# Moving half of a dense layer and the row transposes into the first turns of an attention loop

## The chip, the cores and the metric

The kernel runs on one core of one Trainium2 chip. The metric is the device time of one execution in microseconds (us), as the median of several runs. One execution is also recorded by the hardware profiler, and everything below that speaks of engines, waits and stretches is read from that record.

## The reference, cut to what matters

Four residual layers follow one another on x, which has B = 8 sequences of 128 tokens and 512 features, all in float32. The first two are linear in x and the kernel joins them into one matrix M; what is left of the second layer beside it is a low-rank term per sequence (A, b) and a bias.

```
x = x + L0(x)     # weight quantized to a codebook, plus a low-rank delta
x = x + L1(x)     # dense 512x512, bias, one of 8 adapters of rank 16 per sequence
x = x + L2(x)     # attention: 32 query heads, 8 key heads, 512 cached keys + 128 new ones
x = x + L3(x)     # dense 512x512, bias, coeff * (x @ (2*mask - 1))
```

In L2 the queries and keys are RMS-normed and rotated: `t1*cos - t2*sin, t2*cos + t1*sin`, with angles `(seqlen + token) * inv_freq`. The kernel folds the norm weights into four tables qA, qB, kA, kB (cosine and sine times weight), each 8 x 128 values on every one of 128 partitions.

## The kernel before, in words

Every float32 product is made of three matrix products: each operand is split into a high part (H, rounded by a cast) and a low part (L, what the rounding left), and high x high, low x high and high x low are added up in PSUM (`passes`). The program has three blocks, one after the other. A block ends when all five engines, SyncE (SP) with its DMA queue among them, have issued what they have in it.

The first block ("prelude") makes M (512 x 512, in four row blocks), then x2 = the activations after two layers, kept transposed as `xTs` (features on partitions, tokens along the free axis). x2 is made in two halves `hf` of 512 tokens (sequences 0 to 3, and 4 to 7) and four blocks `o` of 128 features: `x2_main(hf, o)` is 12 matmuls of 128x512, `x2_low(hf, o)` three more that add the adapter, and ScalarE's `x2_block` adds the bias on the way from PSUM to `xTs`. `low(hf)` makes the adapter's low-rank product, which VectorE (`low_rows`) masks and splits. `turn_rows(b)` transposes x2 of sequence b by four matmuls against the identity, and ScalarE's `rows(b)` copies the result into `acc`, which collects the residual stream. Beside this, VectorE makes the rotation angles (`angle(0)` for the sine, `angle(1)` for the cosine, a chain of dependent operations on 128x512), ScalarE takes their sine, and GpSimd multiplies them by the norm weights (`tables`, L1055). Nine chunks of the attention weights (128x640 each) are loaded, rounded by ScalarE (`round_chunk`, L1115) and split by VectorE (`low_chunk`, L1308). The SP queue's order is written by hand: chunks 6 to 8 wait for `low_chunk` 0 to 2 to free their staging buffers, and only behind chunk 8 stand the 16 small DMAs that gather the cache pages of step 2 (`copy_pages(2, 2)`, issued at L85).

```
for m in range(6, LEAD):
    sp.wait_ge(c_lo, m - STAGES + 1)
    sp.dma_start(stage[m % STAGES], wall[m]).then_inc(c_in[m % STAGES], 16)
copy_pages(2, 2)
```

The second block is attention: 64 steps, one for each pair of key head and sequence, written as a software pipeline of turns -1 to 65. Turn n scores step n, projects queries, keys and values of step n+1, and multiplies the probabilities of step n-1 by the values; from turn 2 on it also projects the output of step n-2. The order of every engine's work in a turn is written by hand in `turn`, with flags for what the first and last turns leave out. The shape of a turn on TensorE (PE): `score(0)`, `project_kv`, `score(1)`, `score(2)`, `score(3)`, `project_q`, the value products, `turn_new_keys`, `turn_queries`, `turn_probs(n, p, 0)`. Between `project_q` and the next `score(0)` lies a chain: VectorE multiplies the queries by the tables (L477 to L481), GpSimd adds (L307), PE transposes (L597), ScalarE casts (kH at L383 and L385, qH at L387), VectorE subtracts (kL, qL). `score(h)` waits for the exponential of head h-2, whose scores stand in the same banks of PSUM. The third block is the last layer.

Of the kernel before, what the change touches and what calls it, by code (L numbers as in the profile page):

```python
# [90 lines left out]

def attention(nc, acc, xTs, qA, qB, kA, kB, ident, key_no, late_from, pages, wH, wL, wr, wall, kv_cache,
              gathered, pages_copied):
# [7 lines left out]
    with ctx:  # L101
# [14 lines left out]
        vH = [sbuf(f"vH{i}", [P, JT, P], F32R) for i in range(2)]  # L116
        vL = [sbuf(f"vL{i}", [P, JT, P], F32R) for i in range(2)]
# [24 lines left out]
        ptH = [sbuf(f"ptH{i}", [P, R * P], F32R) for i in range(3)]  # L142
        ptL = [sbuf(f"ptL{i}", [P, R * P], F32R) for i in range(3)]
        oH = sbuf("oH", [P, R * P], F32R)
        oL = sbuf("oL", [P, R * P], F32R)
# [18 lines left out]
        x_hi = sem("x_hi")  # L164

# [22 lines left out]

        def steps(engine, turn):
# [10 lines left out]
            turn(STEPS + 1, 1, True, False, False, False)  # L200

        block = ctx.enter_context(nc.Block())
# [117 lines left out]
        def _(act):  # L320
            A = nc.scalar
            def place_row(m, parity):


                hold(act, act_passed, q_done, m - 1)
                A.copy(xH[parity][:, :, :], xTs[:, :, bass.ds((m % B) * P, P)]).then_inc(x_hi, 1)

            def turn(n, p, outs, ends, works, begins):
# [18 lines left out]
                if begins and (not isinstance(m, int) or m + 1 < STEPS):  # L347
                    place_row(m + 1, p)
                if works:
                    soft(0)  # L350
                if ends:
                    prob_part(n - 1, 0)
                    prob_part(n - 1, 1)
                if begins:
# [7 lines left out]
                    A.activation(k_w[:, :], kv[q][:, 0, :], ACT.Square, accum_out=k_sum[:, :]).then_inc(k_sq, 1)  # L362
                if works:
                    soft(1)
                    if not isinstance(n, int) or n < STEPS - 2:
# [3 lines left out]
                        A.copy(wH[:, at], wr[:, :]).then_inc(w_hi, 1)  # L369
                if works:  # L370
                    soft(2)
                if ends:
                    prob_part(n - 1, 2)
                if works:
                    soft(3)
                if ends:
                    prob_part(n - 1, 3)
                    prob_part(n - 1, 4)
                if begins:
# [10 lines left out]
                    A.activation(p_q[:, :], p_q[:, :], ACT.Square).then_inc(q_sq, 1)  # L390
                if ends:
# [15 lines left out]
        def _(dve):  # L407
# [11 lines left out]
            def turn(n, p, outs, ends, works, begins):  # L419
# [28 lines left out]
                if begins and (not isinstance(m, int) or m + 1 < STEPS):  # L448
                    low_row(m + 1, p)
                if ends:  # L450
# [49 lines left out]
                if ends:  # L500
                    dve.wait_ge(o_hi, n)
                    rest(oL[:, :], p_o[:, :], oH[:, :]).then_inc(o_lo, 1)

# [4 lines left out]
        def _(pe):  # L508
            def turn(n, p, outs, ends, works, begins):
# [41 lines left out]

                def project_kv():
# [46 lines left out]

                if works:  # L600
                    score(0)
                if ends:
                    turn_probs(n - 1, q, 1)
                if begins:
                    project_kv()
                if outs:
# [3 lines left out]
                if outs:  # L610
                    project_out((2, 3))
                if works:
                    score(2)
                if ends:
# [3 lines left out]
                if begins:  # L618
                    project_q()
                if ends:  # L620
# [11 lines left out]
                if ends:  # L632
                    times_values(4)
                if works:
# [172 lines left out]
def program(nc, xT, seqlens, adapter, table, coeff, mask, codebook, w0, scale_log, loraA, loraBT,  # L807
# [26 lines left out]
    with outer:  # L834
# [14 lines left out]

        weights = ExitStack()  # L850
        wH = sbuf(weights, "wH", [P, 2 * REGION], F32R)
# [5 lines left out]
        with prep:  # L857
# [7 lines left out]
            MH = sbuf(c, "MH", [P, C, D], F32R)  # L865
            ML = sbuf(c, "ML", [P, C, D], F32R)
            aH = sbuf(c, "aH", [P, C, P], F32R)
            aL = sbuf(c, "aL", [P, C, P], F32R)
            bH = sbuf(c, "bH", [P, D], F32R)
            bL = sbuf(c, "bL", [P, D], F32R)  # L870
            AH = sbuf(c, "AH", [P, C, P], F32R)
            AL = sbuf(c, "AL", [P, C, P], F32R)
            loH = [sbuf(c, "loH", [P, HALF_TOKENS], F32R), RH[:, 0, :]]
            loL = [sbuf(c, "loL", [P, HALF_TOKENS], F32R), RL[:, 0, :]]
            trig = sbuf(c, "trig", [P, 2, D])
# [18 lines left out]
            bi1 = sbuf(c, "bi1", [P, C])  # L894
# [16 lines left out]
            spare = slice(REGION + CHUNK, REGION + CHUNK + C * B * P)  # L911
            xH = wH[:, spare].rearrange("p (c t) -> p c t", c=C)
            xL = wL[:, spare].rearrange("p (c t) -> p c t", c=C)
# [9 lines left out]
            pT = [psum(c, f"p_rows{i}", [P, D]) for i in range(2)]  # L923
# [8 lines left out]
             low_done, low_f, low_hi, low_lo, x2_done, x2_out, turned, row_out, trig_in, trig_out, neg_ok, pages_ok,  # L932
# [4 lines left out]
                "low_lo", "x2_done", "x2_out", "turned", "row_out", "trig_in", "trig_out", "neg_ok", "pages_ok", "c_hi",  # L937
# [58 lines left out]
            def _(pool):  # L996
# [51 lines left out]
                rest(bL[:, :], b_raw, bH[:, :]).then_inc(ab_lo, 1)  # L1048

                sn, cs = (trig[:, i, :].rearrange("p (b f) -> p b f", b=B) for i in range(2))  # L1050

                def tables(A_t, B_t, nw, neg):
                    for o, trig_of, w in ((A_t[:, :, 0:64], cs, nw[:, 0:64]), (A_t[:, :, 64:P], cs, nw[:, 64:P]),
                                          (B_t[:, :, 0:64], sn, neg), (B_t[:, :, 64:P], sn, nw[:, 0:64])):
                        Gp.tensor_tensor(o, trig_of, w.rearrange("p (o f) -> p o f", o=1).broadcast_to([P, B, 64]),  # L1055
                                         ALU.mult)

                pool.wait_ge(neg_ok, 2)
                pool.wait_ge(trig_out, 2)
                pool.wait_ge(ab_lo, 2)  # L1060
                tables(qA, qB, nwq, nn[:, 0, :])
                tables(kA, kB, nwk, nn[:, 1, :])

            @block.scalar
            def _(act):
# [37 lines left out]
                def round_ab():  # L1103
                    act.wait_ge(in_ab, 32)
                    A.copy(aH[:, :, :], a_raw).then_inc(ab_hi, 1)
                    A.copy(bH[:, :], b_raw).then_inc(ab_hi, 1)

                def round_x(hf):
                    act.wait_ge(in_x[hf], 16)
                    A.copy(xH[:, :, half(hf)], xTs[:, :, half(hf)]).then_inc(x_hi, 1)  # L1110
# [37 lines left out]
                for i in range(C):  # L1148
                    act.wait_ge(m_done, i + 1)
                    A.copy(MH[:, i, :], pM[i][:, :]).then_inc(m_hi, 1)  # L1150
                act.wait_ge(a_done, 1)
                A.copy(AH[:, :, :], pA[:, :].rearrange("p (c r) -> p c r", c=C)).then_inc(a_hi, 1)

                def low_row(hf):
                    act.wait_ge(low_f, hf + 1)
                    A.copy(loH[hf][:, :], lo_f[hf]).then_inc(low_hi, 1)
# [5 lines left out]
                def rows(b):  # L1162
                    act.wait_ge(turned, b + 1)
                    A.copy(acc[:, b, :], pT[b % 2][:, :]).then_inc(row_out, 1)

                act.wait_ge(in_idx, IDX)
                low_row(0)
                round_chunk(0)
                low_row(1)
                x2_block(0, 0)  # L1170
                act.wait_ge(trig_in, 1)
                A.activation(trig[:, 0, :], trig[:, 0, :], ACT.Sin).then_inc(trig_out, 1)
                act.wait_ge(trig_in, 2)
                A.activation(trig[:, 1, :], trig[:, 1, :], ACT.Sin).then_inc(trig_out, 1)
                round_chunk(1)
                round_chunk(2)
                x2_block(0, 1)
                round_chunk(3)
                x2_block(0, 2)
                round_chunk(4)  # L1180
                round_chunk(5)
                x2_block(0, 3)
                round_chunk(6)
                x2_block(1, 0)
                round_chunk(7)
                rows(0)
                rows(1)
                x2_block(1, 1)
                round_chunk(8)
                rows(2)  # L1190
                rows(3)
                x2_block(1, 2)
                x2_block(1, 3)
                for b in range(4, B):
                    rows(b)

            @block.tensor
            def _(pe):
# [43 lines left out]
                def low(hf):  # L1242
# [4 lines left out]
                    passes(nc, pL[:, :], [(AH[:, i, :], AL[:, i, :], xH[:, i, half(hf)], xL[:, i, half(hf)])  # L1247
                                          for i in range(C)]).then_inc(low_done, 1)

                def x2_main(hf, o):  # L1250
# [3 lines left out]
                    else:  # L1254
                        pe.wait_ge(x2_out, o + 1)
                    s = block_of(o)
                    for i in range(C):
                        matmul(nc, pM[o][:, :], MH[:, i, s], xH[:, i, half(hf)], i == 0, False)
                        matmul(nc, pM[o][:, :], ML[:, i, s], xH[:, i, half(hf)], False, False)
                        matmul(nc, pM[o][:, :], MH[:, i, s], xL[:, i, half(hf)], False, False)  # L1260

                def x2_low(hf, o):
                    s = block_of(o)
                    pe.wait_ge(low_lo, hf + 1)
                    matmul(nc, pM[o][:, :], bH[:, s], loH[hf][:, :], False, False)
                    matmul(nc, pM[o][:, :], bL[:, s], loH[hf][:, :], False, False)
                    matmul(nc, pM[o][:, :], bH[:, s], loL[hf][:, :], False, True).then_inc(x2_done, 1)
# [4 lines left out]

                def turn_rows(b):
                    pe.wait_ge(x2_out, (b // 4 + 1) * C)
                    wait(pe, row_out, b - 1)
                    for o in range(C):
# [244 lines left out]
```

## Time and profile before

| what | value |
|---|---|
| median of 3 runs | 1262.81 us (1260.76 to 1263.02) |
| the profiled execution's own time | 1259.08 us |
| its span, first to last instruction | 1257.3 us |
| PE busy in the span | 1213.2 us (96%) |
| VectorE (DVE) / ScalarE (ACT) / GpSimd (POOL) busy | 980.9 / 788.6 / 843.7 us |
| mean granted TensorE clock | 0.990 |

"Busy" is the time in which an engine had an instruction under way; matmuls are pipelined, and their ends are modelled, so that a row of matmuls is better read by the distance of their starts. "PEclk" is the clock that TensorE was granted, as a share of 2.4 GHz. A bracket at the end of a row of the timeline is the idle time of the engine ahead of that row, and what ended it.

### The profile page before, as it was taken

The page shows a single profiled execution, that of the slowest core. Times are in us where ns is not written, and L with a number is a line of the kernel's source. Part 1 is how long each engine was busy: PE and PEld are TensorE (multiplying, and loading weights), DVE is VectorE, ACT ScalarE, POOL GpSimd, SP SyncE. Part 2 cuts the span into 40 slices and gives each one's busy share as a digit, 9 for nine tenths or more (in the row PEclk, how much of TensorE's full clock was granted, in tenths as well). Part 3 has the DMA queues.
Part 4 walks back from the last instruction along what each step waited for, and adds up shares of the span by engine and source line. Part 5 has one row for each costly group of instructions (what it writes and reads, how often), then busy time and mean ns, then how long its engine had stood idle before and what let it go on. Part 6 is the DMA issues. An engine that isn't in the chain of part 4 may idle for free. (4 is left out here: it accounts for less than half of the span.)

```text
span 1257.3 us, 30751 instructions
## 1 busy us (share of the span) xinstructions
PE 1213.2 (96%) x6928; PEld 1046.4 (83%) x6928; DVE 980.9 (78%) x2195; ACT 788.6 (63%) x1647; POOL 843.7 (67%) x1268
## 2 busy tenths in 40 slices
PE   5897899999999999999999999999999999999988
PEld 3775788888888888888888888888888888888767
DVE  7583788888888888888888888888888888888733
ACT  5344666666666666666666666666666666666544
POOL 5044777777777777777777777777777777777511
PEclk9998999999999999999999999999999999999999
DMA  6113233333233333323333332233333223332045
GB/s 207 55 43 84 71 86 84 86 84 81 68 84 85 85 84 85 85 66 82 84 86 85 85 84 69 78 85 84 85 85 85 71 76 85 84 86 53 1 149 194
DMA packets 234855, 106.62 MB, mean 85 GB/s; under 512 B 152657, under 2 KB 218450, under 8 KB 234706
## 3 DMA queue, kind: packets, MB, share of 16 engines
q1 hardware_dynamic: 233680, 106.20, 32.4%
q10 hardware_dynamic: 1154, 0.18, 0.1%
q8 instruction: 9, 0.15, 0.1%
q14 instruction: 12, 0.10, 0.0%
HBM read 104.20 MB, written 35.65 MB: 111 GB/s over the span
## 5 line engine op out<-in xcount | busy, mean ns | idle before, releaser
L343 ACT ACTIVATE prob<-scores,bias,q_inv 128x640 f32<-128x640 f32 x256 | 227.2, 888 | 297.1 <-DVE bias L438 297.1
L412 DVE TENSOR_TENSOR ptL<-turned,ptH 128x512 fp32r<-128x512 f32 x320 | 221.1, 692 | 104.4 <-ACT ptH L336 101.5
L432 DVE CUSTOM_DVE_ANT_0 scores<-scores,late 128x640 f32<-128x640 f32 x256 | 211.8, 827 | 45.6 <-PE scores L62 36.6
L260 POOL TENSOR_SCALAR prob<-prob,den_inv 128x640 f32<-128x640 f32 x256 | 206.6, 808 | 17.4 <-DVE den_inv L443 17.4
L336 ACT CAST ptH<-turned 128x512 fp32r<-128x512 f32 x320 | 179.5, 584 | 25.8 <-PE turned L538 25.8
L538 PE MATMUL turned<-ident,prob 128*128 128x128 f32 x1280 | 192.2, 273 | 0.1
L538 PEld LDWEIGHTS turned<-ident,prob 128*128 128x128 f32 x1280 | 159.8, 141 | 27.6 <-DVE ptL L412 0.4
L62 PE MATMUL p_q<-wH,xH 128*128 (+1 forms) x512 | 178.5, 349 | 2.8 <-DVE xL L412 2.3
L62 PE MATMUL scores<-kH,qH 128*128 128x320 f32 x512 | 170.6, 333 | 3.7 <-ACT prob L343 2.6
L62 PE MATMUL p_q<-wH,xL 128*128 (+1 forms) x512 | 173.3, 339 | 0.0
L62 PE MATMUL p_q<-wL,xH 128*128 (+1 forms) x512 | 173.3, 338 | 0.0
L62 PE MATMUL scores<-kL,qH 128*128 128x320 f32 x512 | 158.9, 310 | 0.0
L62 PE MATMUL scores<-kH,qL 128*128 128x320 f32 x512 | 158.5, 310 | 0.0
L62 PE MATMUL p_o<-ptH,vH 128*128 128x512 f32 x320 | 147.6, 461 | 2.5 <-DVE ptL L412 1.9
L62 PE MATMUL p_o<-ptH,vL 128*128 128x512 f32 x320 | 126.5, 395 | 0.0
L62 PE MATMUL p_o<-ptL,vH 128*128 128x512 f32 x320 | 126.3, 395 | 0.0
L307 POOL TENSOR_TENSOR q_u<-q_u,q_w 128x512 f32<-128x512 f32 x64 | 83.6, 1306 | 54.2 <-DVE q_u L481 54.2
L62 PEld LDWEIGHTS scores<-kH,qH 128*128 128x128 f32 x512 | 97.0, 190 | 21.2 <-issue 10.6
L313 POOL TENSOR_SCALAR q_mean<-q_sums 128x4 f32<-128x4 f32 x64 | 12.4, 194 | 146.2 <-DVE q_sums L498 146.2
L62 PEld LDWEIGHTS p_q<-wH,xH 128*128 128x128 f32 x512 | 97.7, 191 | 11.4 <-DVE xL L412 2.5
L62 PEld LDWEIGHTS p_q<-wL,xH 128*128 128x128 f32 x512 | 97.6, 191 | 10.4
L62 PEld LDWEIGHTS p_q<-wH,xL 128*128 128x128 f32 x512 | 97.8, 191 | 8.2
(232 smaller groups left out, 2908.0 us busy)
## 6 DMA issues: line engine op xcount, KB each, us to landing
gathered<-in_kv_cache SPq DMA_DIRECT2D x1024, 32.0 KB, 2.1
wr<-in_wall SPq DMA_DIRECT2D x64, 320.0 KB, 3.3
k_raw<-gathered SPq DMA_DIRECT2D x64, 256.0 KB, 3.6
v_raw<-gathered SPq DMA_DIRECT2D x64, 256.0 KB, 4.0
raw_mask<-in_mask SPq DMA_DIRECT2D x8, 1024.0 KB, 5.6
xTs<-in_xT SPq DMA_DIRECT2D x2, 1024.0 KB, 11.3
out<-y SPq DMA_DIRECT2D x8, 256.0 KB, 2.1
r_raw<-in_wall SPq DMA_DIRECT2D x5, 320.0 KB, 2.9
```

Of the source, the lines that this page charges most:

```text
L62: return nc.tensor.matmul(o, l, r, start=start, stop=stop)
L260: done = Gp.tensor_scalar(prob[p][:, h, :], prob[p][:, h, :], den_inv[p][:, h:h + 1], 1.0, ALU.mult, ALU.mult)
L307: Gp.tensor_tensor(q_u[:, :, :], q_u[:, :, :], q_w[:, :, :], ALU.add).then_inc(q_ready, 1)
L313: Gp.tensor_scalar(q_mean[:, :], q_sums[:, :], 1.0, P * EPS, ALU.mult, ALU.add).then_inc(q_mean_ok, 1)
L336: A.copy(ptH[j % 3][:, :], turned[BANK[j]][:, :]).then_inc(pt_hi, 1)
L343: A.activation(prob[p][:, h, :].rearrange("p (a k) -> p a k", a=2), scores[h % 2][:, :, 0:HALF], ACT.Exp, bias=bias[p][:, h:h + 1], scale= ...
L412: return V.tensor_tensor(o, full, high.bitcast(FP32), ALU.subtract)
L432: V.tensor_tensor_reduce(out=s, in0=s, in1=late[:, :, :], scale=1.0, scalar=LOWEST, op0=ALU.subtract, op1=ALU.max, accum_out=row_max[:, h: ...
L538: last = nc.tensor.transpose(turned[BANK[j]][:, h * P:(h + 1) * P], prob[buffer][:, h, j * P:(j + 1) * P], ident[:, :])
```

## The change

1. x2 of the second half of the tokens (`x2(1, o)`, 60 matmuls) leaves the prelude. The four blocks stand now in attention's turns: blocks 0 and 1 in turn -1, blocks 2 and 3 in turn 0. ScalarE's four `x2_block` go with them.
2. All eight row transposes leave the prelude: rows 0 to 3 at the start of turn -1 (copied to `acc` by VectorE), rows 4 to 7 in turn 1, each between two pieces of PE's work (copied by ScalarE).
3. The angles stand directly behind the splitting of M on VectorE, ahead of AL; ScalarE's two sines stand around the cast of A.
4. The rotation tables are made by VectorE, behind `low_rows(0)` and `low_rows(1)`, and no longer by GpSimd.
5. So that the operands live long enough, M's tiles become attention's ptH, ptL, oH and oL, and some other buffers share memory. The operations on them are the same.

```
+                if is_turn(n, -1):
+                    for b in range(4):
+                        turn_row(b)
...
                 if works:
                     score(0)
+                if is_turn(n, 1):
+                    turn_row(4)
...
+                if is_turn(n, 0):
+                    x2(2)
+                if is_turn(n, 1):
+                    turn_row(6)
                 if works:
                     score(2)
+                if is_turn(n, 1):
+                    turn_row(7)
...
                 if begins:
                     project_q()
+                if is_turn(n, -1):
+                    x2(0)
+                if is_turn(n, 0):
+                    x2(3)
...
+                if is_turn(n, -1):
+                    x2(1)
```

```
+                def turn_row(b):
+                    if b == 4:
+                        pe.wait_ge(x2_out, C)
+                    if b >= 4:
+                        wait(pe, row_out, b)
+                    for o in range(C):
+                        last = nc.tensor.transpose(row_at[b][:, o * P:(o + 1) * P], xTs[:, o, b * P:(b + 1) * P],
+                                                   ident[:, :])
+                    last.then_inc(row_turned, 1)
```

```
+                angle(1, 0.25, float(np.float32(np.pi / 2)))
+                dve.wait_ge(a_hi, 1)
+                rest(AL[:, :, :], pA[:, :].rearrange("p (c r) -> p c r", c=C), AH[:, :, :]).then_inc(a_lo, 1)
+                low_chunk(0)
+                low_chunk(1)
+                low_rows(0)
+                dve.wait_ge(neg_ok, 2)
+                dve.wait_ge(trig_out, 2)
+                tables(qA, qB, nwq, nn[:, 0, :])
+                low_chunk(2)
+                low_rows(1)
+                tables(kA, kB, nwk, nn[:, 1, :])
+                for m in range(3, LEAD):
                     low_chunk(m)
```

The first place is VectorE in the prelude, behind the four subtractions that make ML. Before, it went on with AL, the masked low-rank rows (W from pL) and only then the angles (qA and trig):

```order
L1308 TENSOR_TENSOR ML<-pM,MH 128x512 [waits m_hi] x4
L1308 TENSOR_TENSOR AL<-pA,AH 128x512 [waits a_hi]
L1427 TENSOR_TENSOR W<-pL,sel 128x512 [waits low_done]
L1308 TENSOR_TENSOR loL<-W,loH 128x512 [waits low_hi]
L1439 TENSOR_TENSOR qA<-invs,pos 128x512
L1410 TENSOR_SCALAR qA<-qA 128x512 [waits dv]
L1411 TENSOR_SCALAR qA<-qA 128x512 [waits dv]
L1412 TENSOR_SCALAR qA<-qA 128x512 [waits dv]
L1414 SCALAR_TENSOR_TENSOR trig<-qA 128x512 [waits dv]
L1414 SCALAR_TENSOR_TENSOR trig<-qA,trig 128x512 [waits dv] x2
L1417 TENSOR_SCALAR trig<-trig 128x512 [waits dv]
```

Now, from the last operations of the second angle on (the angles' space is a part of acc, and A's low part is called aL):

```order
L1464 SCALAR_TENSOR_TENSOR acc<-qA,acc 128x512 [waits dv] x2
L1466 TENSOR_SCALAR acc<-acc 128x512 [waits dv]
L1467 TENSOR_SCALAR acc<-acc 128x512 [waits dv]
L1358 TENSOR_TENSOR aL<-pA,aH 128x512 [waits a_hi]
L1358 TENSOR_TENSOR wL<-wr,wH 128x640 [waits c_hi]
L1358 TENSOR_TENSOR wL<-r_raw,wH 128x640 [waits c_hi]
L1474 TENSOR_TENSOR W<-pL,sel 128x512 [waits low_done]
L1358 TENSOR_TENSOR RL<-W,RH 128x512 [waits low_hi]
L1488 TENSOR_TENSOR qA<-acc,nwq 128x8x64 [waits trig_out,neg_ok]
L1488 TENSOR_TENSOR qA<-acc,nwq 128x8x64
L1488 TENSOR_TENSOR qB<-acc,nn 128x8x64
L1488 TENSOR_TENSOR qB<-acc,nwq 128x8x64
```

The angles moved ahead of aL, two of the weight chunks (wL) moved ahead of the low-rank rows, and the third chunk stands behind four table operations.

The second place is ScalarE from the end of attention's turn -1 to the end of turn 0. Before (late is the key mask, prob the exponentials, kH and qH the operands of the next scores):

```order
L390 ACTIVATE p_q<-p_q 128x512 [waits q_parts]
L398 ACTIVATE late<-key_no,late_from 128x640
L326 CAST xH<-xTs 128x512 [waits q_done]
L343 ACTIVATE prob,den<-scores,bias,q_inv 128x640 [waits bias_ok]
L359 COPY kv<-p_q 128x256 [waits k_added,kv_done]
L362 ACTIVATE k_w,k_sum<-kv 128x128 [waits kv_copied,k_mean_ok]
L343 ACTIVATE prob,den<-scores,bias,q_inv 128x640 [waits bias_ok]
L369 CAST wH<-wr 128x640 [waits w_in]
L343 ACTIVATE prob,den<-scores,bias,q_inv 128x640 [waits bias_ok] x2
L383 CAST kH<-k_raw 128x512 [waits scored,kv_in1]
L385 CAST kH<-scores 128x128 [waits k_turned]
L387 CAST qH<-turned 128x512 [waits q_turned]
```

Now, from the mask of turn -1 on:

```order
L448 ACTIVATE late<-key_no,late_from 128x640
L360 CAST xH<-xTs 128x512 [waits q_done]
L349 ACTIVATE xTs<-turned,bi 128x512 [waits x2_sum]
L377 ACTIVATE prob,den<-scores,bias,q_inv 128x640 [waits bias_ok]
L397 COPY kv<-p_q 128x256 [waits k_added,kv_done]
L400 ACTIVATE k_w,k_sum<-kv 128x128 [waits kv_copied,k_mean_ok]
L377 ACTIVATE prob,den<-scores,bias,q_inv 128x640 [waits bias_ok]
L409 CAST wH<-wr 128x640 [waits w_in]
L349 ACTIVATE xTs<-p_o,bi 128x512 [waits x2_sum]
L377 ACTIVATE prob,den<-scores,bias,q_inv 128x640 [waits bias_ok] x2
L349 ACTIVATE xTs<-p_o,bi 128x512 [waits x2_sum]
L431 CAST kH<-k_raw 128x512 [waits scored,kv_in1]
```

Three writes of xTs (L349) have come in, one of them directly ahead of the cast of kH; a fourth stands ahead of late.

The third place is ScalarE in turn 1, now (acc from p_o is the copy of a row):

```order
L377 ACTIVATE prob,den<-scores,bias,q_inv 128x640 [waits bias_ok]
L354 COPY acc<-p_o 128x512 [waits row_turned]
L370 CAST MH<-turned 128x512 [waits prob_turned] x2
L397 COPY kv<-p_q 128x256 [waits k_added,v_lo,kv_done]
L400 ACTIVATE k_w,k_sum<-kv 128x128 [waits kv_copied,k_mean_ok]
L354 COPY acc<-p_o 128x512 [waits row_turned]
L377 ACTIVATE prob,den<-scores,bias,q_inv 128x640 [waits bias_ok]
L409 CAST wH<-wr 128x640 [waits w_in]
L354 COPY acc<-p_o 128x512 [waits row_turned]
L377 ACTIVATE prob,den<-scores,bias,q_inv 128x640 [waits bias_ok]
L354 COPY acc<-p_o 128x512 [waits row_turned]
L370 CAST MH<-turned 128x512 [waits prob_turned]
```

The four copies (L354) are new; the rest stands in the order that it had.

## Rows read from the trace of the kernel before

**Rows 1.** Busy time by stage: length, PE, PEld, DVE, ACT, POOL (instructions), clock, DMA:

```profile
83.00:101.00 18.00, 14.48 (x77) 11.72 (x77) 12.40 (x11) 10.18 (x18) 10.92 (x6) 1.00 0.22 64
101.10:113.80 12.70, 6.99 (x30) 5.38 (x30) 3.90 (x9) 5.25 (x11) 4.29 (x9) 0.81 0.60 128
113.80:130.70 16.90, 12.35 (x58) 10.87 (x58) 9.22 (x26) 8.19 (x19) 13.06 (x19) 0.80 0.32 75
130.70:147.40 16.70, 15.41 (x90) 13.59 (x88) 12.54 (x31) 10.65 (x25) 12.67 (x19) 0.93 0.33 82
147.40:164.20 16.80, 16.80 (x100) 14.71 (x100) 13.98 (x32) 10.99 (x25) 12.60 (x19) 1.00 0.33 82
```

**Rows 2.** Timeline, the prelude's end and attention's first instruction:

```profile
99.76 1.08 ACT L1164 COPY acc<-p_rows 128x512 f32<-128x512 f32 x2 [0.32 <-PE p_rows L1277]
101.11 0.62 ACT L326 CAST xH<-xTs 128x512 fp32r<-128x512 f32 x1 [0.28 <-PEq L857]
```

**Rows 3.** Timeline of SP's queue, the prelude's last DMAs:

```profile
81.85 2.16 SPq L992 DMA_DIRECT2D r_raw<-in_wall  x2
85.22 11.77 SPq L85 DMA_DIRECT2D gathered<-in_kv_cache  x16
```

**Rows 4.** Timeline of VectorE in the prelude, from ML on:

```profile
50.40 2.47 DVE L1308 TENSOR_TENSOR ML<-pM,MH 128x512 fp32r<-128x512 f32 x4
60.56 0.69 DVE L1308 TENSOR_TENSOR AL<-pA,AH 128x512 fp32r<-128x512 f32 x1 [7.68 <-ACT AH L1152]
...
67.99 0.69 DVE L1439 TENSOR_TENSOR qA<-invs,pos 128x512 f32<-128x512 f32 x1
...
72.27 0.43 DVE L1417 TENSOR_SCALAR trig<-trig 128x512 f32<-128x512 f32 x1
...
78.96 0.82 DVE L1308 TENSOR_TENSOR wL<-wr,wH 128x640 fp32r<-128x640 f32 x1
80.36 5.10 DVE L1308 TENSOR_TENSOR wL<-r_raw,wH 128x640 fp32r<-128x640 f32 x3 [0.58 <-ACT wH L1115]
```

**Rows 5.** Groups by line and shape, GpSimd from 60 to 101:

```profile
L1055 POOL TENSOR_TENSOR kA<-trig,nwk 128x512 f32<-128x512 f32 x2 | 3.7, 1866 | 0.0
```

**Rows 6.** Timeline of ScalarE in the prelude:

```profile
59.94 0.59 ACT L1152 CAST AH<-pA 128x512 fp32r<-128x512 f32 x1 [9.92 <-PE pA L62]
...
74.56 1.28 ACT L1172 ACT_TABLE_LOAD   x1
75.86 0.63 ACT L1172 ACTIVATE trig<-trig 128x512 f32<-128x512 f32 x1
```

**Rows 7.** Timeline of PE, from the low-rank product to the first half's end:

```profile
61.31 0.80 PE L62 MATMUL pL<-wH,AH 128*128 128x512 f32 x1 [1.40 <-DVE AL L1308]
...
65.75 0.39 PE L62 MATMUL pM<-wH,MH 128*128 128x512 f32 x1
...
79.12 0.39 PE L62 MATMUL pM<-loL,bH 128*128 128x512 f32 x1
```

**Rows 8.** Timeline of PE in attention, end of turn -1:

```profile
112.06 0.73 PE L597 MATMUL turned<-ident,q_u 128*128 128x128 f32 x4 [2.50 <-POOL q_u L307]
113.79 0.63 PE L62 MATMUL scores<-kH,qH 128*128 128x320 f32 x1 [1.00 <-DVE qL L412]
...
119.41 0.31 PE L62 MATMUL scores<-kL,qH 128*128 128x320 f32 x1
```

**Rows 9.** Timeline of PE, end of turn 0:

```profile
129.03 0.66 PE L597 MATMUL turned<-ident,q_u 128*128 128x128 f32 x4 [3.12 <-POOL q_u L307]
...
130.69 0.64 PE L62 MATMUL scores<-kH,qH 128*128 128x320 f32 x1
```

**Rows 10.** Timeline of ScalarE, end of turn 0:

```profile
126.06 0.61 ACT L383 CAST kH<-k_raw 128x512 fp32r<-128x512 f32 x1
126.56 0.27 ACT L385 CAST kH<-scores 128x128 fp32r<-128x128 f32 x1
129.73 0.59 ACT L387 CAST qH<-turned 128x512 fp32r<-128x512 f32 x1 [2.90 <-PE turned L597]
```

**Rows 11.** Timeline of ScalarE and PE in turn 1:

```profile
137.21 0.89 ACT L343 ACTIVATE prob<-scores,bias,q_inv 128x640 f32<-128x640 f32 x1 [0.49 <-DVE bias L438]
...
138.09 0.71 ACT L369 CAST wH<-wr 128x640 fp32r<-128x640 f32 x1
...
138.24 0.42 PE L62 MATMUL scores<-kH,qH 128*128 128x320 f32 x1 [1.29 <-ACT prob L343]
```

More of the change, by code:

```diff
@@ L89, in page_copier, with __init__, main, low @@
     return copy_pages
+class Dense:
+    def __init__(self, MH, ML, bH, bL, xH, xL, loH, loL, bias):
+        self.MH, self.ML, self.bH, self.bL = MH, ML, bH, bL
+        self.xH, self.xL, self.loH, self.loL, self.bias = xH, xL, loH, loL, bias
+    def main(self, nc, o, out):
+        s = slice(o * P, (o + 1) * P)
+        for i in range(C):
+            matmul(nc, out, self.MH[i][:, s], self.xH[:, i, :], i == 0, False)
+            matmul(nc, out, self.ML[i][:, s], self.xH[:, i, :], False, False)
+            matmul(nc, out, self.MH[i][:, s], self.xL[:, i, :], False, False)
+    def low(self, nc, o, out):
+        s = slice(o * P, (o + 1) * P)
+        matmul(nc, out, self.bH[:, s], self.loH, False, False)
+        matmul(nc, out, self.bL[:, s], self.loH, False, False)
+        return matmul(nc, out, self.bH[:, s], self.loL, False, True)
 def attention(nc, acc, xTs, qA, qB, kA, kB, ident, key_no, late_from, pages, wH, wL, wr, wall, kv_cache,
-              gathered, pages_copied):
+              gathered, pages_copied, dense, vH1, vL1):
     ctx = ExitStack()
@@ L140, in attention @@
         den_inv = [sbuf(f"den_inv{i}", [P, R]) for i in range(2)]
[L142 to L145, printed above, removed]
+        ptH, oH = dense.MH[0:3], dense.MH[3]
+        ptL, oL = dense.ML[0:3], dense.ML[3]
         table_out = sbuf("table_out", [P, 1])
@@ L187, in hold, with is_turn @@
             engine.sem_inc(passed, 1)
+        def is_turn(n, which):
+            return isinstance(n, int) and n == which
         def steps(engine, turn):
@@ L321, in _, with x2_block, copy_row @@
             A = nc.scalar
+            def x2_block(o):
+                act.wait_ge(x2_done, o + 1)
+                A.activation(xTs[:, o, HALF_TOKENS:2 * HALF_TOKENS], x2_at[o], ACT.Identity, bias=dense.bias[:, o:o + 1]
+                             ).then_inc(x2_out, 1)
+            def copy_row(b):
+                act.wait_ge(row_turned, b + 1)
+                A.copy(acc[:, b, :], row_at[b]).then_inc(row_out, 1)
             def place_row(m, parity):
@@ L1047, in _ @@
                 rest(aL[:, :, :], a_raw, aH[:, :, :]).then_inc(ab_lo, 1)
[L1048 to L1062, printed above, removed]
+                rest(bL, b_raw, bH).then_inc(ab_lo, 1)
             @block.scalar
@@ L1253, in x2_main @@
                         pe.wait_ge(x_lo, 1)
[L1254 to L1260, printed above, removed]
+                    dense[hf].main(nc, o, pM[o][:, :])
                 def x2_low(hf, o):
-                    s = block_of(o)
                     pe.wait_ge(low_lo, hf + 1)
-                    matmul(nc, pM[o][:, :], bH[:, s], loH[hf][:, :], False, False)
-                    matmul(nc, pM[o][:, :], bL[:, s], loH[hf][:, :], False, False)
-                    matmul(nc, pM[o][:, :], bH[:, s], loL[hf][:, :], False, True).then_inc(x2_done, 1)
+                    dense[hf].low(nc, o, pM[o][:, :]).then_inc(x2_done, 1)
                 def x2(hf, o):
@@ L1271, in x2 @@
                     x2_low(hf, o)
[L1273 to L1276, printed above, removed]
-                        last = nc.tensor.transpose(pT[b % 2][:, block_of(o)], xTs[:, o, b * P:(b + 1) * P], ident[:, :])
-                    last.then_inc(turned, 1)
                 x2_main(0, 0)
```

163 lines of the change are left out of this document (91 added, 72 removed).

## The prediction

> **What bounds the kernel now.** I read the busy time by stage first. From turn 2 on PE has no idle time at all, 16.80 of 16.80 us; in the three stages ahead of it it has: 5.7 us of 12.70 in turn -1, 4.5 us of 16.90 in turn 0, 1.3 us of 16.70 in turn 1, and its granted clock there is 0.81, 0.80 and 0.93 against 1.00 (distances below tell which matmuls ran at which level) [rows 1]. So whatever is late at the start of turn 2 stays late to the end, and a turn saved or filled before it counts in full. Next the end of the prelude: the last thing is ScalarE's copy of the rows, over at 100.84, and attention starts at 101.1 [rows 2]. That is PE's own tail: x2's second half and the transposes take the stage from 83 to 101. Then what else must be over before attention may start: SP's queue requests the last weight chunk at 84.0, starts to issue the 16 gathers at 85.22 and is done at 96.99 [rows 3]. That is only 3.9 us ahead of the end, so it is the next bound, and it is released by VectorE's third `low_chunk`.
>
> **What is removed from the prelude.** 60 matmuls and 32 transposes from PE, eight copies and four `x2_block` from ScalarE, eight table products from GpSimd. PE's first half ends with the matmul at 79.12 [rows 7].
>
> **The angles ahead of AL.** VectorE is idle for 7.68 us behind ML, from 52.9 to 60.56 [rows 4]. The first angle runs from 67.99 to 72.70, 4.7 us [rows 4]; the second has no first product (0.69) and one operation more (0.43), so 4.45. Together 9.15 us from 52.9: they end at 62.0. AL, which started at 60.56, starts at 62.0: 1.45 us late, and PE's low-rank product with it, from 61.31 [rows 7] to 62.75. ScalarE's first sine with its table load (1.28 + 0.63 [rows 6]) fits between 57.5 and the cast of A at 59.94. PE is idle 1.45 us longer, and as before starts at half speed.
>
> **SP's queue.** The low-rank product lasts until 65.75 in the old trace [rows 7], so 67.3 now (half a microsecond either way for the clock). By then VectorE has done chunks 0 and 1 (0.82 each [rows 4]), whose casts follow the second sine at 62.7. Then `low_rows(0)` with ScalarE's cast between, 2.1 us as in the old trace (low-rank product over at 65.9, the angle's first product at 67.99 [rows 4, 7]): 69.6. Four table products on VectorE at 0.69 each, the price of the same kind of product of two 128x512 operands, one of them broadcast [rows 4]: 72.3. Chunk 2: 73.1. The trace has no table product on VectorE; the bounds are 0.43 (the cheapest 128x512 operation [rows 4]) and 1.87 (GpSimd's, while VectorE worked too [rows 5]), so 71.3 to 77.8; I take 0.69, as the operands have the same shape and nothing else runs on GpSimd. SP then requests chunk 8, needs the same 1.2 us to the first gather, from 84.0 to 85.22, and 11.77 us for the 16 [rows 3]: 74.7, 86.4. The others are earlier: PE's first half ends at 79.5 + 1.45 = 81.0, ScalarE 0.8 later; VectorE has `low_rows(1)` and four products until 77.9, six chunks at 0.82 until 82.8 (the three of 1.7 us each [rows 4] ran beside GpSimd, as did its own at 1.87 [rows 5]), and 0.9 of small operations: 83.7. So SP's gathers end the prelude, and attention starts at 86.6 instead of 101.1: **gain 14.5 us**.
>
> **Turn -1.** Counted from its start. Rows 0 to 3 are 16 transposes; four take 0.73 us in a row that starts at half speed [rows 8], so up to 2.9 us where PE waited 1.4 us for xL anyway. PE leaves the low clock so much earlier, so the key projection ends at about the old time. VectorE's four copies out of PSUM (0.43 to 0.69 each, at most 2.8) lie in its idle time: it is busy 3.90 of 12.70 us [rows 1]. x2(0) is 15 matmuls at 0.227 (60 matmuls from 65.75 to 79.12 [rows 7]): 3.4 us, where PE waited 2.50 us for GpSimd's query sum and 0.3 for the key [rows 8]. It ends with that sum. x2(1), another 3.4, then lies partly in the chain to `score(0)`, which was 1.0 us of idle and 0.7 of transposes [rows 8]: behind the transposes at 11.6, it ends at 15.05, where `score(0)` stood at 12.7. **Cost 2.4 us.**
>
> **Turn 0.** PE now comes from 3.4 us and more of dense work, so `score(0)` to `score(1)` take 3.25 us at full speed instead of 5.8 (113.79 to about 119.6 [rows 8]): -2.55. x2(2): +3.4. It covers the wait for head 1's exponential, 1.3 of idle and 0.15: -1.45. x2(3), 3.4, lies in the 3.12 us wait for the query sum and its surroundings [rows 9]: 0. But ScalarE's `x2_block(3)` is put ahead of the cast of kH: it waits for x2(3), takes 0.69, and only behind it come 0.61, 0.27 and 0.59 [rows 10] and VectorE's two subtractions. From the query transposes to the next `score(0)` it was 1.66 us [rows 9]; now 2.75: +1.1. **Cost 0.5 us.**
>
> **Turn 1.** Four row transposes cost PE 0.35 to 0.73 each. They share one bank (p_o), so each waits for the copy before it, and copy 6 stands behind the exponential of head 1 and the weight cast: those end at 138.7, so copy 6 (0.54, half of [rows 2]) ends at 139.3 without any other delay. Copies 4 and 5 have by then moved the exponential by 0.6 or more. Row 7, 0.35, and `turn_probs(2)`, 0.35, come ahead of `score(3)`, which started at 138.24 [rows 11]; now about 2.4 later, and 0.4 more for a half-speed stretch that starts later. **Cost 2.8 us.** The bounds: 0.3 (1.6 of transposes less the 1.29 idle [rows 11]) and 4.5 (each of four handshakes adds 1.1).
>
> **The sum.** -14.5 + 2.4 + 0.5 + 2.8 = -8.8 us. The profiled execution's 1259.08 becomes 1250.3. The runs' median stood 3.7 above the profiled one, so 1262.81 becomes 1254.0. That is 0.7% faster.
>
> **The clock, row and rule.** Half-speed stretches stand behind PE's idle times of 1.40, 2.50 and 3.12 us, and none behind 1.29 [rows 7 to 9, 11]. The gap that I leave ahead of turn 1 is 1.6 us, so the sum pays for one. The Trainium skill, TensorE: Matmul & The Clock Gate, HAM oscillation, has it that TensorE falls back when it waits and pays the climb again each time, and stays up where it is kept fed. By a strict reading of that for the filled ramp the fall ahead of turn 1 is gone, and the time would be the third rival's.
>
> **The rivals.**
> - *The ramp is dearer.* ScalarE's in-order queue waits in front of each moved write; if two more of them stall the exponentials by 2 us each, the ramp costs 9 to 11 and the net is 4: 1259. For it: ScalarE is both writer and consumer of every handshake. Against: it is busy 8.19 of 16.90 us [rows 1].
> - *The gathers don't come forward.* If VectorE's third chunk waits (tables at 1.87, or the low-rank product at half speed throughout), the prelude ends 5 to 8 us later: 1260 to 1262, no change.
> - *The clock stays up in turn 1*: 1.3 us at full speed is won and x2(1) hides better; with gathers 1 us earlier the net is -11.5: 1251.
> - *Nothing of the moved work is hidden.* 60 matmuls are 13.6 us, 32 transposes 2.8 at full speed, three handshakes 1.1 each: 19.7. If PE's waits in turns -1 to 1 simply stand again behind the inserted work (because what it waits for is made by queues that the work holds up), that is 19.7 - 14.5 = 5 us slower: 1268. It decides from the point where less than 5.2 us of the 11.5 us of idle [rows 1] is filled. Against: the longest waits, 2.50 and 3.12, are for GpSimd, whose input does not depend on x2.
>
> **How the numbers follow.** Forecast (net 6 to 11) 0.62; dearer ramp (2.5 to 6) 0.15; clock and earlier gathers (over 11) 0.10; late gathers, within 2.5 us, 0.07; nothing hidden 0.06. About 0.2%, 2.5 us, is what a measurement of this kernel can tell from no change. Faster 0.87, same 0.07, slower 0.06. Ends: from the bounds of turn 1 and of the tables, 1250 below; the dearer ramp above, 1259.5.
>
> **What would show it.** Attention's first cast at 86 to 87 with SP's last gather just ahead of it; AL at 62.0; table products of 0.69 and chunks of 0.82 on VectorE; `score(0)` of turn 0 15 us after the start, of turn 1 32.3, of turn 2 52 (46.3 before). The forecast is wrong if the gathers end past 90, or if turn 2 starts more than 56 us after attention's start.

## The result and the profile after

The changed kernel took 1250.18 us (median of 4 runs, 1249.28 to 1250.70) against 1261.78 us (4 runs, 1259.75 to 1263.02): ratio 0.9909, 95% interval 0.9892 to 0.9926, 11.6 us faster. Forecast were 1254.0 us and 8.8 us faster, with a range of 1250.0 to 1259.5; the measured time lies at its lower end. The profiled executions (the records) stand 8.9 us apart, 1250.18 (span 1248.4) against 1259.08.

Busy time by stage after the change, columns as in [rows 1]. The stages are the gap ahead of attention and turns -1, 0 and 1:

```profile
83.00:87.17 4.17, 0.00 (x0) 0.00 (x0) 0.16 (x2) 0.00 (x0) 0.00 (x0) 0.57 0.14 42
87.17:102.80 15.63, 15.12 (x75) 13.24 (x76) 7.38 (x14) 7.07 (x14) 5.36 (x11) 0.90 0.49 114
102.80:119.90 17.10, 15.70 (x88) 13.69 (x86) 8.34 (x24) 8.82 (x20) 11.30 (x18) 1.00 0.27 66
119.90:139.20 19.30, 16.61 (x105) 14.32 (x105) 12.83 (x31) 12.80 (x28) 12.79 (x19) 1.00 0.31 74
```

PE's idle time in turn -1 fell from 5.7 to 0.5 us and in turn 0 from 4.5 to 1.4; in turn 1 it rose from 1.3 to 2.7. Ahead of them stands a new hole in which no compute engine works. SP's queue, against [rows 3], tells why:

```profile
65.03 0.34 SPq L1093 DMA_DIRECT2D wr<-in_wall  x1
65.77 7.76 SPq L1093 DMA_DIRECT2D r_raw<-in_wall  x2
74.75 11.77 SPq L85 DMA_DIRECT2D gathered<-in_kv_cache  x16
87.17 0.40 SPq L238 DMA_DIRECT2D k_raw<-gathered  x1
```

The 16 gathers start at 74.75 (74.7 was forecast) and end at 86.52, and attention's first DMA stands behind them. VectorE, against [rows 4], released them:

```profile
51.41 2.48 DVE L1358 TENSOR_TENSOR ML<-pM,MH 128x512 fp32r<-128x512 f32 x4
...
62.78 0.68 DVE L1358 TENSOR_TENSOR aL<-pA,aH 128x512 fp32r<-128x512 f32 x1
...
67.96 0.69 DVE L1474 TENSOR_TENSOR W<-pL,sel 128x512 f32<-128x512 f32 x1 [2.22 <-PE pL L62]
...
69.95 1.29 DVE L1488 TENSOR_TENSOR qA<-acc,nwq 128x512 f32<-128x512 f32 x2
...
72.36 0.82 DVE L1358 TENSOR_TENSOR wL<-r_raw,wH 128x640 fp32r<-128x640 f32 x1
...
83.17 0.06 DVE L1513 MEMSET minus_one<- 128x1 f32 x1
```

The first row shows a trap: ML started 1.0 us later than in [rows 4], ahead of anything the change touches. So the stages are counted from that row in all records below. In attention, PE, with the rows that answer to [rows 8, 9, 11]:

```profile
87.21 2.79 PE L621 MATMUL scores<-ident,xTs 128*128 128x128 f32 x12 [5.69 <-PEq L961]
...
90.46 0.37 PE L62 MATMUL p_q<-wH,xH 128*128 128x256 f32 x1
...
102.83 0.30 PE L62 MATMUL scores<-kH,qH 128*128 128x320 f32 x1
...
119.93 0.41 PE L62 MATMUL scores<-kH,qH 128*128 128x320 f32 x1 [1.43 <-DVE qL L462]
...
124.16 0.66 PE L621 MATMUL p_o<-ident,xTs 128*128 128x128 f32 x4 [0.78 <-ACT acc L354]
...
126.37 0.66 PE L621 MATMUL p_o<-ident,xTs 128*128 128x128 f32 x4 [0.68 <-ACT acc L354]
...
129.12 0.66 PE L621 MATMUL p_o<-ident,xTs 128*128 128x128 f32 x4 [1.21 <-ACT acc L354]
...
139.12 0.41 PE L62 MATMUL scores<-kH,qH 128*128 128x320 f32 x1
```

The rows of `score(0)` at 102.83, 119.93 and 139.12 bound the turns. The three waits in turn 1, 2.67 us, are all for ScalarE's copy of the row before.

Where the 8.9 us of the records lie, before against after (us):

| stretch | before | after | difference | forecast |
|---|---|---|---|---|
| first 50 us, to ML | 50.40 | 51.41 | +1.0 | 0 |
| ML to attention's start | 50.70 | 35.76 | -14.9 | -14.5 |
| turn -1 | 12.69 | 15.66 | +3.0 | +2.4 |
| turn 0 | 16.90 | 17.10 | +0.2 | +0.5 |
| turn 1 | 16.75 | 19.19 | +2.4 | +2.8 |
| turns 2 to 62 | 1031.28 | 1029.74 | -1.5 | 0 |
| turn 63 to the end | 78.58 | 79.54 | +1.0 | 0 |

### The profile page after: what moved, and what is told of

It reads as the page before. It is cut to its first block and busy times, and to the rows that moved or that the text cites. A ratio compares the mean times of both kernels' runs of the same rounds, so it can differ in the third digit from the quotient of the medians.

```text
span 1248.4 us, 30748 instructions
## 1 busy us (share of the span) xinstructions
PE 1208.4 (97%) x6928; PEld 1044.5 (84%) x6928; DVE 981.1 (79%) x2207; ACT 786.5 (63%) x1643; POOL 829.1 (66%) x1260
## 5 line engine op out<-in xcount | busy, mean ns | idle before, releaser
L462 DVE TENSOR_TENSOR ML<-turned,MH 128x512 fp32r<-128x512 f32 x320 | 220.9, 691 | 103.9 <-ACT MH L370 101.3
L285 POOL TENSOR_SCALAR prob<-prob,den_inv 128x640 f32<-128x640 f32 x256 | 206.3, 806 | 19.0 <-DVE den_inv L493 17.1
L370 ACT CAST MH<-turned 128x512 fp32r<-128x512 f32 x320 | 179.5, 583 | 25.0 <-PE turned L595 24.8
L62 PE MATMUL p_o<-MH,vH 128*128 128x512 f32 x320 | 147.3, 460 | 2.4 <-DVE ML L462 1.9
L62 PE MATMUL p_o<-ML,vH 128*128 128x512 f32 x320 | 126.1, 394 | 0.0
L62 PE MATMUL p_o<-MH,vL 128*128 128x512 f32 x320 | 126.0, 394 | 0.0
L62 PE MATMUL p_o<-wH,MH 128*128 (+1 forms) x268 | 106.2, 396 | 1.5 <-DVE ML L462 1.4
L62 PE MATMUL p_o<-wH,ML 128*128 (+1 forms) x268 | 105.8, 395 | 0.0
```

The lines of the kernel that those rows point to most:

```text
L62: return nc.tensor.matmul(o, l, r, start=start, stop=stop)
L285: done = Gp.tensor_scalar(prob[p][:, h, :], prob[p][:, h, :], den_inv[p][:, h:h + 1], 1.0, ALU.mult, ALU.mult)
L370: A.copy(ptH[j % 3][:, :], turned[BANK[j]][:, :]).then_inc(pt_hi, 1)
L462: return V.tensor_tensor(o, full, high.bitcast(FP32), ALU.subtract)
```

## The experiments

Ratios are to the kernel before, run on the same chip, with 95% intervals. All stages come from the records.

**The prelude's edits alone.** The kernel before with VectorE's and ScalarE's new order, tables on VectorE, and nothing moved into attention.

```
-                low_rows(0)
                 do(V.tensor_tensor(fr3, ...
                 angle(0, 0.0, 0.0)
+                angle(1, 0.25, float(np.float32(np.pi / 2)))
...
+                low_chunk(0)
+                low_chunk(1)
+                low_rows(0)
...
+                tables(qA, qB, nwq, nn[:, 0, :])
+                low_chunk(2)
```

> The kernel before with parts 3 and 4 of the change alone: angles directly behind ML, tables by VectorE; x2's second half and all transposes stay in the prelude. My theory: SP's gathers come forward by 10 us but bound nothing, since PE's tail still ends the prelude, and AL is 1.5 to 2.2 us late, so 1.5 to 2 us slower than before: ratio 1.001 to 1.002. Rival, that earlier angles and VectorE's tables are themselves worth time (weight chunks at 0.82 instead of 1.8 us): 3 us or more faster, ratio 0.997 or less.

Measured: 1261.43 us, ratio 1.0002 (0.9993 to 1.0012), no change. Its record shows both halves of the theory's first sentence: gathers from 73.83, 11 us earlier than in [rows 3], and attention at 100.3 all the same.

AL on VectorE's timeline (start, length, engine, line):

```profile
61.80 0.68 DVE L1303 TENSOR_TENSOR AL<-pA,AH 128x512 fp32r<-128x512 f32 x1
```

The gathers on SP's queue in the same record:

```profile
73.83 11.77 SPq L85 DMA_DIRECT2D gathered<-in_kv_cache  x16
```

And the first row transposes on PE's timeline, with no wait behind the row:

```profile
83.87 1.03 PE L1272 MATMUL p_rows<-ident,xTs 128*128 128x128 f32 x8
```

AL is 1.2 us late, counted from ML (11.37 against 10.16). The loss that I expected from it did not come: the first transposes, at 83.87, don't wait, where before they waited 1.72 us for ScalarE's write of xTs, which had stood behind chunk casts. From ML to attention it is 49.86 us, 0.8 less than before, and turn 0 is 0.8 shorter too; but turns 2 to 62 (1032.3 us) and the end (79.8 us) are 1.0 and 1.2 us longer than in the record of before. So these edits are worth nothing alone in the runs; they only clear the way for what is moved.

**The tables back on GpSimd**, the rest changed. The two `tables` calls go from VectorE's list to GpSimd's, as before the change.

> The changed kernel with the eight table products back on GpSimd. My theory: the third weight chunk on VectorE no longer stands behind four products (2.4 us), but chunks 0 to 2 take 1.7 instead of 0.82 us beside GpSimd, so SP's gathers start 1 to 1.5 us earlier and attention with them, ratio to the changed kernel 0.999. Rival, that VectorE's tables are what brings the gathers forward: 3 us or more slower than the changed kernel, ratio to before 0.993 or more.

Measured: 1251.64 us, ratio 0.9927 (0.9910 to 0.9943); the interval overlaps the changed kernel's. From ML to attention it is 36.06 us against 35.76, so neither expectation came out. VectorE's timeline has the low-rank rows W and the third chunk:

```profile
70.38 0.69 DVE L1488 TENSOR_TENSOR W<-pL,sel 128x512 f32<-128x512 f32 x1 [1.60 <-PE pL L62]
...
72.89 1.92 DVE L1372 TENSOR_TENSOR wL<-r_raw,wH 128x640 fp32r<-128x640 f32 x1
```

From W's start to the third chunk's end it is 4.43 us here and 5.22 in the changed kernel (67.96 to 73.18): 0.8 less, although the first three chunks cost 1.45 to 1.92 us beside GpSimd instead of 0.82. But W starts 17.64 us behind ML, 1.1 later than in the changed kernel, because TensorE ran all of the low-rank product at half speed: from its first matmul to the first one of x2 it took 5.28 us against 4.24. So the gathers start 23.64 us behind ML instead of 23.34, and the record hides a gain of up to 0.8 us ahead of attention. Turn -1 took 16.83 us against 15.66. That is the clock as well, and not the tables. The stage from attention's start to the query projection, first in the changed kernel and then here (columns as in [rows 1]):

```profile
87.17:92.60 5.43, 4.92 (x28) 4.75 (x29) 3.43 (x6) 3.01 (x6) 0.10 (x1) 0.70 0.89 172
88.80:95.40 6.60, 6.10 (x29) 5.93 (x29) 3.78 (x6) 3.01 (x6) 0.10 (x1) 0.56 0.89 191
```

The granted clock was 0.70 and 0.56, and the rest of the turn is 10.23 us in both. What the place of the tables is worth at one and the same clock, no run shows.

**x2's second half in one piece** at the start of turn -1, and ScalarE's four `x2_block` in one piece with it.

```
+                    for o in range(4):
+                        x2(o)
                     for b in range(4):
                         turn_row(b)
...
-                if is_turn(n, 0):
-                    x2(2)
```

> The changed kernel with all four blocks of x2's second half back to back at the start of attention's turn -1, ahead of the row transposes; same work, but in none of PE's waits. My theory, that the gain is work lying in waits: turn -1 is 13.6 us longer less the 3 us it cost in the changed kernel, plus 1.7 for half speed, turn 0 stays at about 17, so 11 to 13 us slower than the changed kernel, about the time before, ratio 1.000 to 1.002. Rival, that the place does not matter because PE's total work is the same: ratio as the changed kernel, 0.991.

Measured: 1263.25 us, ratio 1.0020 (1.0010 to 1.0030): slower than before. Turn -1 took 27.96 us and PE's waits were back in it and in turn 0, as in [rows 8, 9]. PE's timeline has them:

```profile
111.34 0.66 PE L665 MATMUL turned<-ident,q_u 128*128 128x128 f32 x4 [2.52 <-POOL q_u L332]
...
128.36 0.66 PE L665 MATMUL turned<-ident,q_u 128*128 128x128 f32 x4 [3.11 <-POOL q_u L332]
```

From ML to turn 2 it is 99.45 us against 87.71 changed and 97.04 before. The same work in the same block is 11.7 us dearer for standing outside the waits. So the shorter prelude alone gains nothing: the gain needs the moved work to lie in PE's waits. It is also the rival "nothing hidden" made real.

**The kernel before, a second time.**

> The kernel before, unchanged, for a second record of it: its profiled execution took 1259.08 us where the runs took 1259.75 to 1263.02. My theory: the difference between executions lies in the stretches at half clock in the prelude's tail and turns -1 to 1, 1 to 3 us, and the length from turn 2 on agrees within 0.5 us. Rival: it is spread over all turns, or lies in the loads of the first 50 us.

Measured: 1260.64 us, 1.56 more than its first record. My theory fell and the rival's second half holds: ML starts at 51.78 instead of 50.40, 1.4 us of the difference, and from ML to turn 2 the two agree (97.16 and 97.04 us), as do turns 2 to 62 (1031.41 and 1031.28).

**The changed kernel again, and two of its costs taken away.** The changed kernel on another chip:

> The changed kernel as it is, on the same chip as the three that follow, to compare them with it. Ratio to before 0.991 to 0.992. In its record, attention should start 35.5 to 36 us after VectorE's first ML, and turns 0, 1 and 2 should start 15.7, 32.8 and 52.0 us after attention, whatever the first 50 us take.

Measured: 1249.06 us, ratio 0.9908 (0.9893 to 0.9923). Attention 35.80 us behind ML, turns 0, 1 and 2 at 15.7, 32.8 and 52.0 us.

Gathers first:

```
                 copy_pages(1, 1)
+                copy_pages(2, 2)
                 for m in range(6, LEAD):
                     sp.wait_ge(c_lo, m - STAGES + 1)
                     sp.dma_start(stage[m % STAGES], wall[m]).then_inc(c_in[m % STAGES], 16)
-                copy_pages(2, 2)
```

> The changed kernel with SP's 16 gathers of step 2 issued ahead of the requests of weight chunks 6 to 8, directly behind the gathers of step 1. My theory, that the gathers behind the third low_chunk end the prelude: attention then starts when VectorE's last small operation is over, 3.3 to 3.8 us earlier (32 to 32.5 us behind ML instead of 35.8), ratio to the changed kernel 0.997. Rival, that something else ends the prelude at nearly the same time, or the chunks come late: within 1 us of the changed kernel.

Measured: 1248.19 us, ratio 0.9905 (0.9890 to 0.9920). SP's queue in its record, with attention's first DMA in the last row:

```profile
73.79 0.57 SPq L1094 DMA_DIRECT2D wr<-in_wall  x1
74.41 0.90 SPq L1094 DMA_DIRECT2D r_raw<-in_wall  x2
84.08 0.40 SPq L238 DMA_DIRECT2D k_raw<-gathered  x1
```

VectorE's last operation of the prelude and its first of attention:

```profile
83.52 0.06 DVE L1513 MEMSET minus_one<- 128x1 f32 x1
84.74 0.69 DVE L462 TENSOR_TENSOR xL<-xTs,xH 128x512 fp32r<-128x512 f32 x1 [1.16 <-ACT xH L360]
```

Attention starts 32.53 us behind ML, 3.3 less, and 0.5 us behind VectorE's last operation: the gathers were the end of the prelude. The span is 3.1 us shorter (1244.9 against 1248.0), but the runs' median only 0.9. So the runs alone did not show the 3.3 to 3.8 us that I expected, and it was run again:

> The kernel with the gathers first once more. Its record has attention 3.25 us earlier than the changed kernel and a span 3.1 us shorter, but its runs' median only 0.9 us. What is open: whether the runs hide the gain in the spread of the first 50 us or take it back. If hidden, ratio to before 0.988 to 0.989 and a record that again starts attention 32.5 us behind ML; if taken back, 0.991 as the changed kernel.

Measured: 1244.87 us, ratio 0.9882 (0.9867 to 0.9898), attention 31.32 us behind ML. Of the 1.2 us between the two records, most comes from the clock: the first matmuls behind ML wait 2.24 us in both, and then run at half speed in the first record and at full in the second. The gain is in both records; of the runs, only the second show it, and their interval still touches the changed kernel's (0.9893 to 0.9923).

Rows 4 to 7 one place earlier:

```
+                if is_turn(n, 1):
+                    turn_row(4)
                 if works:
                     score(0)
                 if is_turn(n, 1):
-                    turn_row(4)
+                    turn_row(5)
```

> The changed kernel with rows 4 to 7 of turn 1 moved one place earlier: row 4 ahead of score(0), row 5 behind it, row 6 behind score(1), row 7 behind score(2), copies ahead of exponential 0, behind it, ahead of exponential 1, behind exponential 2. My theory, that turn 1's 2.4 us is PE waiting three times for ScalarE's copy out of the one bank (2.67 us in all): the waits go, a wait for exponential 1 of up to 1.3 us comes back, turn 1 is 17.0 to 17.8 us instead of 19.2, ratio to the changed kernel 0.9985. Rival, that the turn is longer because of ScalarE's four copies themselves: turn 1 stays at 19 or more.

> The kernel with rows 4 to 7 one place earlier once more, for the same question: turn 1 was 16.6 instead of 19.2 us in its record, the runs' median 0.9 us above the changed kernel. If the spread of the first 50 us hides it, ratio to before 0.989 and turn 1 at 16.6 again; if it is taken back, 0.991.

Measured: 1249.99 us, ratio 0.9910 (0.9895 to 0.9925), and again 1248.75 us, 0.9900 (0.9886 to 0.9915). Turn 1 took 16.60 us in both records, 2.6 less; of PE's waits for copies one is left (the second row on PE's timeline of the first record):

```profile
117.50 0.41 PE L62 MATMUL scores<-kH,qH 128*128 128x320 f32 x1 [0.98 <-DVE qL L462]
...
119.24 0.66 PE L621 MATMUL p_o<-ident,xTs 128*128 128x128 f32 x4 [0.60 <-ACT acc L354]
...
134.10 0.41 PE L62 MATMUL scores<-kH,qH 128*128 128x320 f32 x1
```

The four copies are still there, so it was the waits and not ScalarE's work; row 4 now lies in PE's wait ahead of `score(0)`, and turn 0 is no longer for it (17.1 us). But half of it was given back: from turn 63 to the end both records have 80.9 us against 79.5. The edit alone does not bring that, as the next kernel has it too, and its end took 79.4 us. What differs is the granted clock (the last share ahead of the DMA columns). From turn 63 to the end, the first record here and then the next kernel's:

```profile
1163.51:1244.38 80.87, 70.02 (x320) 55.67 (x318) 32.36 (x58) 36.37 (x47) 17.29 (x18) 0.94 0.41 134
1159.18:1238.59 79.41, 67.35 (x320) 53.62 (x318) 32.54 (x58) 35.98 (x47) 17.33 (x18) 0.98 0.41 136
```

The same 320 matmuls kept PE busy 2.7 us longer at a granted clock of 0.94 than at 0.98. Why it was lower in these two records was not tried. The runs agree with a gain of half of the 2.6 us, or with none.

**Both edits, and one more.**

> Both of the edits above in one kernel. If the two costs are independent, 4.8 to 6 us faster than the changed kernel, ratio to before 0.987 to 0.988. If the earlier start only moves the wait into turn -1 (pages not yet loaded, or a longer stretch at half clock), less than 4 us.

Measured: 1243.06 us, ratio 0.9870 (0.9853 to 0.9886), 6.0 us below the changed kernel on the same chip, at the upper end of what was expected; the interval lies clear of the changed kernel's. Attention 31.36 us behind ML, turn 1 16.60 us, turn 63 to the end 79.4. Turn -1 was 14.14 instead of 15.66 us, since PE started attention at full speed (last section). So of what the record gained, 1.5 us are the clock's and not the edits'.

Then the write of x2's last block behind the cast of the cached keys (it leaves its place behind `soft(3)`):

```
                     A.copy(kH[:, 0:CACHE], k_raw[q][:, :]).then_inc(cache_hi, 1)
+                    if is_turn(n, 0):
+                        x2_block(3)
```

> Both edits of the faster kernel (gathers first, rows early), and ScalarE's write of x2's last block moved from ahead of the cast of the cached keys (kH from k_raw) to behind it. My theory, that this write stands in the chain at the end of turn 0: turn 0, 17.1 us long, becomes 0.4 to 0.7 us shorter, ratio to before 0.9865. Rival, that the chain is set by the queries and VectorE: turn 0 stays within 0.1 us.

Measured: 1241.13 us, ratio 0.9854 (0.9839 to 0.9870), the fastest kernel here; its interval overlaps that of the one without this edit. Turn 0 took 16.43 instead of 17.11 us. The write on ScalarE's timeline, and turn 1's `score(0)` on PE's, which had waited 0.98 us:

```profile
110.32 0.69 ACT L349 ACTIVATE xTs<-p_o,bi 128x512 f32<-128x512 f32 x1 [1.90 <-PE p_o L62]
...
112.03 0.41 PE L62 MATMUL scores<-kH,qH 128*128 128x320 f32 x1
```

The wait is gone, and the turn is 0.7 us shorter, the length of the write. So it did stand in that chain, at its full price.

## Why the prediction was right, and where its sizes were off

- *SP's gathers end the prelude*: right, and the largest term. 14.9 us counted from ML, 14.5 forecast. The angles lie in VectorE's hole, table products took 0.65 to 0.69 us, chunks 0.82. That the gathers start at 74.75 where 74.7 was forecast is luck: ML was 1.0 us late, and the way from ML to the gathers was 23.34 us where the forecast has 24.3 (74.7 less 50.4). It also missed 0.65 us between SP's last gather and the first instruction (0.2 assumed).
- *Turn -1*: mechanism right, 0.6 us too cheap. The row transposes took 3.25 us at half speed (87.21 to 90.46) where I had taken 2.9 as the upper end and counted them as wholly repaid. The query projection starts 5.43 us behind attention's start (92.60); before it was 4.80 (105.90).
- *Turn 0*: +0.2 for +0.5. The full-speed start, the covered waits and the extra chain through `x2_block(3)` are all in the records; the last was shown by moving it (-0.7). From the query transposes to `score(0)` it took 2.47 us (117.46 to 119.93), where 2.75 was forecast.
- *Turn 1*: +2.4 for +2.8, and that this is close is in part luck. The handshake on one bank was right and shown: `score(3)` starts 10.03 us behind `score(0)`, and the forecast has it at 9.95 (7.55 in [rows 9, 11], and 2.4). But the forecast kept the half-speed stretch at the turn's start and added 0.4 to it. It did not happen in the changed kernel's two records: TensorE stayed at 2.4 GHz over a 1.43 us gap. The key projection's first matmul on PE's timeline, before and after:

```profile
133.08 0.36 PE L62 MATMUL p_q<-wH,xH 128*128 128x256 f32 x1
...
121.70 0.36 PE L62 MATMUL p_q<-wH,xH 128*128 128x256 f32 x1
```

  It stood 2.39 us behind `score(0)`, and now 1.77, of which 0.44 are row 4's transposes. So the full speed won 1.1 us, and the moved rows cost 3.5 us where 2.4 was forecast: two misses that offset each other. In the step of the clock the third rival's mechanism was the better one. The rule named there (Trainium skill, TensorE: Matmul & The Clock Gate, HAM oscillation) agrees with the trace in this place in so far as TensorE, fed with the moved work, stayed up: the granted clock was 1.00 in turns 0 and 1, where it had been 0.80 and 0.93.
- *What was not in the sum*: ML 1.0 late, 61 steady turns 0.025 us shorter each (-1.5), the end 1.0 longer, and the profiled execution of before, which was a quick one: 1259.08, below the other four runs. Most of the end's 1.0 is the clock: 13.1 us behind turn 63's start PE comes out of a wait of 1.92 us before and 1.91 after, and in the 12 us around that point (1190.7 to 1202.7 and 1180.9 to 1192.9) the granted clock was 1.00 before and 0.86 after. The stages of the sum came to -9.3 where it has -8.8, and what was not in it to +0.5; that the two records stand 8.9 us apart is right to 0.1 only by this. Adding the difference of 3.7 us to the changed kernel's 1250.3 was the step that missed; its own profiled execution took 1250.18, the median itself. That is most of the distance from 1254.0 to 1250.2.
- *The rivals*: "the clock stays up in turn 1" had both of its conditions in the records, the clock and gathers 1.0 us nearer to ML. By the classes of the prediction the runs' 11.6 us are its (over 11), and the records' 8.9 the forecast's (6 to 11); its 11.5 was not reached in the records, as the moved rows were dearer. "Gathers don't come forward" and "dearer ramp" fell by the records; "nothing hidden" was real once the work was put in one piece, at 2.4 us above before in the records (99.45 against 97.04) where I had 5.

## What to carry to other kernels

Dense work that depends on little is worth most inside the waits of a pipeline's first turns: turns -1 and 0 together grew by 3.2 us with it spread out and by 15.3 with it in one piece. When a block is shortened, look at once for what ends it next, a DMA queue's plain issue time among it: 11.8 us of small gathers behind a wait for weights cost 3.3 us in the records here, and one moved line gave them back. A row of small moved pieces that share one PSUM bank makes a handshake of each: place each so that other work of the engine lies between it and the copy that it waits for. In the records that took 2.6 us off turn 1; the runs do not show it clearly.

## What the runs showed of the hardware that was not expected

- TensorE's level behind the same gap differs between executions of the same code. Ahead of attention, the kernels with the gathers first idle 2.24 or 2.25 us. PE's timeline has the transposes behind it at half speed in the first record of the gathers-first kernel:

```profile
84.12 2.79 PE L621 MATMUL scores<-ident,xTs 128*128 128x128 f32 x12 [2.24 <-PEq L961]
```

and at full in its second record and in both kernels with more edits, the first of which has this row:

```profile
81.65 1.50 PE L621 MATMUL scores<-ident,xTs 128*128 128x128 f32 x12 [2.24 <-PEq L961]
```

 Behind 1.40 us ahead of the low-rank product it stood at half speed in both records of the kernel before ([rows 7] is one) and at full in six records of changed kernels, so there the level did not follow from the gap's length alone either. In one record of the gathers-first kernel the clock fell in the middle of turn 1 behind waits of 0.77, 0.67 and 1.20 us, and the turn took 20.74 instead of 19.17 us. So differences of 1 to 2 us between single records are no evidence; stage lengths that two records share are better, as long as the granted clock agrees too.
- The first 50 us, the same code in all kernels here, took 50.1 to 52.7 us up to ML. The spread of one kernel's runs is of the same size, 1 to 6 us; how much of it comes from there only the profiled ones can say.
- The steady turns are 16.91 us on average in both records of the kernel before and 16.92 in the prelude-only one, which has the same buffers, and 16.87 to 16.88 in all with the new ones, though PE's instructions are the same. That the place of the buffers in memory does it was only thought of, not tried.
